# Second attention of a language-model tower: the norm's statistics of all batches in front of the loop, and score stacks of three slots

## The chip, the cores and the metric

The kernel runs on one core of one Trainium2 chip. The metric is device time in microseconds (us) of one execution. The engines are PE (TensorE; PEld its weight loads), DVE (VectorE), ACT (ScalarE), POOL (GpSimd) and SP (SyncE, which here only issues transfers).

## What is computed

A tower of two layers over 16 sequences of 256 tokens, width 256: an embedding, an attention and a mixture layer, then a second attention and a second mixture layer. Only the second attention is touched. With `h` of shape (16, 256, 256), 16 heads of 16 columns:

```python
h = h + _L1_attn_ref(_layernorm(h, axis=-1), ...)

mu = jnp.mean(x, axis=-1, keepdims=True)
var = jnp.var(x, axis=-1, keepdims=True)
xn = (x - mu) / jnp.sqrt(var + 1e-05) * ln_g + ln_b
q, k, v = ...                       # xn @ Wq + bq, and so on
p = (pe @ Wp).reshape(S, H, dh)
content = jnp.einsum('bihd,bjhd->bhij', q + u_bias, k)
pos = _relative_shift(jnp.einsum('bihd,jhd->bhij', q + v_bias, p))
attn = jax.nn.softmax((content + pos) * scale, axis=-1)
head = jnp.einsum('bhij,bjhd->bihd', attn, v).reshape(B, S, Dm)
return head @ Wo + bo
```

## The kernel before, in words

The second attention is `attention1_stage` (L1547 to L2043). One step handles one head of one sequence ("batch"); there are 16 x 16 = 256 steps and a lag of 62 behind them. Each engine has its own program, written by hand: a function `step(s, u, has)` lists what that engine does in step s for the head that is k steps old, and `steps` (L482) writes out the first 64 steps one by one, puts the next 192 in a loop of 6 rounds of 32 steps (two batches a round), and writes out the last 62. An engine executes in order, so a wait holds up all that follows on it.

A batch b is prepared in the 16 steps from s = 16 b on (`prepare` of each engine). In step 0 DVE takes mean and variance of the batch's two tiles of 128 tokens (L1979 `bn_stats`, L1983 `bn_aggr`, L1985). In step 1 ACT takes the square root (L1906). In step 2 DVE makes `rstd` and `shift` (L1989, L1991) and ACT writes the normed rows `a_xn` (L1912). In step 3 PE turns them (L1789), in step 4 ACT copies the result out (L1918, `a_x_full`) and POOL splits it into two fp16 parts, hi and lo (L1748, L1750, `a_xT`). In steps 5, 7 and 9 PE projects q, k and v (L512, 12 matmuls each, weights `a_wq`, `a_wk`, `a_wv`), and ACT and POOL take out and split q, q with the second bias ("qv") and k.

SP stores these parts to DRAM and loads them back stacked (`stack_load`, L1645): for one head the 64 partitions of `a_stack_q` hold q in four slots of 16 rows, hi and lo alternating, and those of `a_stack_k` hold k as hi, hi, lo, lo, so that one matmul over 64 rows gives the sum of all four products of the parts. Heads with even number use partitions 0 to 63, odd ones 64 to 127. Per batch and kind (qv, q, k) there are 8 loads of 64 KB, each into 16 partitions; `a_pstack`, for the position projection p, is loaded once. `load` (L1666) spreads them over two steps (qv) or four steps (q and k).

In each step of the steady state PE makes the position scores of one head (L1848, `a_pps`, 21 steps after the head's own) and the content scores of an earlier one (L1854, `a_sc`, 30 steps after). ACT or DVE, in turn, copies the position scores out (L1897, `a_raw`). SP writes them to DRAM (L1684) and reads them back shifted by one (L1691, `a_pos`). DVE adds them to the content scores and takes the row maximum (L2025, `a_neg`, `a_nmax`), ACT takes the exponential (L1942, `a_prob`), PE turns it (L1863, `a_tp`), ACT or DVE copies that (L1950, L2020, `a_pT`), and for four heads at a time PE multiplies by v (L1876, `a_ob`). The matmul `a_tp` of a step waits for the exponentials of the step before; the score matmuls of a step wait for `a_nmax` of two steps before.

ACT holds one table of functions at a time. Square root and exponential are in different tables, so an `ACT_TABLE_LOAD` stands in front of each change of function. Copies and the identity stand in both.

Of the kernel before, what the change touches and what calls it, by code (L numbers as in the profile page):

```python
# [9 lines left out]
ALU = mybir.AluOpType  # L10
ACT = mybir.ActivationFunctionType
AX = mybir.AxisListType

P = 128
B, T, C = 16, 256, 256
NT = B * T // P
# [4 lines left out]
class Count:  # L21
# [10 lines left out]
    def wait(self, engine):  # L32
        engine.wait_ge(self.sem, self.base + self.n)
# [116 lines left out]
EPS = 1e-5  # L150
# [1396 lines left out]
def attention1_stage(nc, a, h, w_dram, bias, v_bias, p_dram):  # L1547
# [10 lines left out]
    PV = LEAD + 5  # L1558
    TURN_O, PROJECT_O = 59, 61
    LAG = 62  # L1560
    assert PV + 3 + H - 1 < TURN_O
    dram = {n: nc.dram_tensor(f"a1_{n}", [B, 2, CK, P, T], FP16, kind="Internal").ap() for n in ("q", "qv", "k")}
    pos_dram = nc.dram_tensor("a1_pos", [2 * H, T * (T + 1)], FP32, kind="Internal").ap()
    with ExitStack() as ctx:
# [11 lines left out]
        nil = room.sb("nil", [P, 1])  # L1576
        rinv = room.sb("rinv", [P, 2, HH])
        identf = room.sb("identf", [P, P])
        st = room.sb("st", [P, 2, 6])
        mv = room.sb("mv", [P, 2, 2])  # L1580
        var = room.sb("var", [P, 2])
        root = room.sb("root", [P, 2])
        rstd = room.sb("rstd", [P, 2])
        shift = room.sb("shift", [P, 2])
        blank = room.sb("blank", [P, 1])
        xn = room.sb("xn", [P, 2, C])
        x_full = room.sb("x_full", [P, CK, T])
# [41 lines left out]
        y_summed, y_added = room.sem("y_summed"), room.sem("y_added")  # L1629
        block = ctx.enter_context(nc.Block())  # L1630

        def first(u, has, k):

            return has(k) and (u - k) % H == 0

        def item(u, k):

            v = (u - k) % U
            hd = v % H
            return v, hd // 2, slice(hd % 2 * R, hd % 2 * R + R)  # L1640

        def queries(t):
            return slice(t, T, 2)

        def stack_load(engine, src_of, dst, kind, k, n):  # L1645

            par, slot = 1 - k // 4, 3 - k % 4
            src = src_of(slot // 2 if kind in ("k", "p") else slot % 2)
            engine.dma_start(dst[par * R + slot * DH:par * R + (slot + 1) * DH, :, :].rearrange("p (k j) n -> p k (j n)", k=CK),
                             src.rearrange("k (two d j) t -> two d k (j t)", two=2, d=DH)[par]).then_inc(n, 16)  # L1650

        @block.sync
        def _(sp):
            sp.dma_start(o_bias[:, :], a["a1_bo"]).then_inc(b_loaded, 16)
            for i, n in enumerate(("q", "k", "v", "o")):
                for q in range(2):
                    sp.dma_start(w[n][q][:, :, :], w_dram[i, q]).then_inc(w_loaded, 16)
            for k in range(8):
                stack_load(sp, lambda q: p_dram[q], pstack, "p", k, p_loaded)

            def store(n, b):
                for ck in range(CK):
                    sp.dma_start(dram[n][bass.ds(b, 1), :, ck, :, :].rearrange("b q p t -> p (b q) t"),
                                 part[n][:, :, ck, :]).then_inc(stored[n], 16)

            def load(n, s, u, has, lag, parts):  # L1666

                if has(lag) and 0 <= (u - lag) % H < 8 // parts:
                    b = held(sp, has.per(lag, H))
                    c = (u - lag) % U // H  # L1670
                    at = (u - lag) % H * parts
                    if at == 0:
                        landed, freed = held(sp, b * 32 + 32), held(sp, b * H - H)
                        wait(sp, stored[n], landed)
                        wait(sp, p_ready if n == "qv" else s_ready, freed)
                    for k in range(at, at + parts):
                        stack_load(sp, lambda q: dram[n][bass.ds(b, 1), q].rearrange("b k p t -> (b k) p t"), stacks[n][c], n, k,
                                   loaded[n][c])

            def step(s, u, has):  # L1680
                if has(PRE + 1):
                    v = (u - PRE - 1) % U
                    wait(sp, p_taken[v % 2], has.per(PRE + 1, 2) + 1)
                    sp.dma_start(pos_dram[v, 0:T * (T + 1)].rearrange("(p n) -> p n", p=P),  # L1684
                                 raw[v % 4][:, :, :].rearrange("p t c -> p (t c)")).then_inc(p_out[v % 4], 16)
                if has(PRE + 4):
                    v = (u - PRE - 4) % U
                    landed = held(sp, has.per(PRE + 4, 4) * 16 + 16)
                    wait(sp, masked, s - PRE - 4 - 7)
                    sp.wait_ge(p_out[v % 4], landed)  # L1690
                    sp.dma_start(pos[v % 8][:, :],  # L1691
                                 pos_dram[v, T:T * (T + 1)].rearrange("(p n) -> p n", p=P)).then_inc(p_in[v % 8], 16)
                if first(u, has, STORE_Q):
                    b = held(sp, has.per(STORE_Q, H))
                    done = held(sp, b * 2 + 1)
                    wait(sp, q_split, done)
                    store("q", b)
                if first(u, has, STORE_QV):
                    b = held(sp, has.per(STORE_QV, H))
                    done = held(sp, b * 2 + 2)  # L1700
                    wait(sp, q_split, done)
                    store("qv", b)
                if first(u, has, STORE_K):
                    b = held(sp, has.per(STORE_K, H))
                    done = held(sp, b + 1)
                    wait(sp, k_split, done)
                    store("k", b)
                load("qv", s, u, has, LOAD, 4)
                load("q", s, u, has, LOAD + 2, 2)
                load("k", s, u, has, LOAD + 6, 2)  # L1710
            steps(sp, NH, LAG, step, U)
# [71 lines left out]
        def _(pe):  # L1783
# [47 lines left out]
            def step(s, u, has):  # L1831
                if has(PRE):
                    v = item(u, PRE)[0]
                    if isinstance(s, int) and s == PRE:
                        pe.wait_ge(p_loaded, 128)
                    if v % H == 0:
                        pe.wait_ge(loaded["qv"][v // H], (has.per(PRE, U) + 1) * 128)
                    wait(pe, p_taken[v % 2], has.per(PRE, 2))
                if has(LEAD):
                    v = item(u, LEAD)[0]  # L1840
                    if v % H == 0:
                        for n in ("q", "k"):
                            pe.wait_ge(loaded[n][v // H], (has.per(LEAD, U) + 1) * 128)
                    wait(pe, masked, s - LEAD - 1)
                for t in range(2):
                    if has(PRE):
# [52 lines left out]
        @block.scalar  # L1899
        def _(act):  # L1900
            def prepare(s, u, has):
                if first(u, has, 1):
                    b = has.per(1, H)
                    wait(act, var_ready, b + 1)
                    wait(act, shift_ready, b)
                    act.activation(root[:, :], var[:, :], ACT.Sqrt).then_inc(root_ready, 1)  # L1906
                if first(u, has, 2):
                    b = has.per(2, H)
                    wait(act, shift_ready, b + 1)
                    wait(act, x_turned, b)  # L1910
                    for t in range(2):
                        act.activation(xn[:, t, :], h[:, bass.ds(b * 2 + t, 1), :].rearrange("p o c -> p (o c)"), ACT.Identity,  # L1912
                                       bias=shift[:, t:t + 1], scale=rstd[:, t:t + 1]).then_inc(xn_ready, 1)
                if first(u, has, SPLIT_T + 1):
                    b = has.per(SPLIT_T + 1, H)
                    wait(act, x_turned, b + 1)
# [55 lines left out]
        @block.vector  # L1972
        def _(dve):
            def prepare(s, u, has):
                if first(u, has, 0):
                    b = has.per(0, H)
                    wait(dve, xn_ready, b * 2)
                    for t in range(2):
                        dve.bn_stats(st[:, t, :], h[:, bass.ds(b * 2 + t, 1), :].rearrange("p o c -> p (o c)")).then_inc(st_done, 1)  # L1979
                    wait(dve, st_done, b * 2 + 2)  # L1980
                    dve.memset(nil[:, :], 0.0)
                    for t in range(2):
                        dve.bn_aggr(mv[:, t, :], st[:, t, :]).then_inc(mv_done, 1)  # L1983
                    wait(dve, mv_done, b * 2 + 2)
                    dve.tensor_scalar(var[:, :], mv[:, :, 1], 1.0 + EPS, EPS * EPS, ALU.mult, ALU.add).then_inc(var_ready, 1)  # L1985
                if first(u, has, 2):
                    b = has.per(2, H)
                    wait(dve, root_ready, b + 1)
                    dve.reciprocal(rstd[:, :], root[:, :]).then_inc(rstd_ready, 1)  # L1989
                    wait(dve, rstd_ready, b + 1)  # L1990
                    dve.scalar_tensor_tensor(shift[:, :], mv[:, :, 0], -1.0, rstd[:, :], ALU.mult, ALU.mult).then_inc(shift_ready, 1)  # L1991
                if first(u, has, PROJECT_V + 1):
                    b = has.per(PROJECT_V + 1, H)
                    c = (u - PROJECT_V - 1) % U // H
# [682 lines left out]
```

## Time and profile before

| | |
|---|---|
| median of 3 runs | 2690.85 us (2687.72 to 2692.44) |
| the profiled execution's own time | 2698.37 us |
| its span | 2696.7 us |
| second attention in it | about 1074 to 1745 us |
| busy: PE, DVE, ACT, POOL | 74%, 60%, 51%, 38% of the span |

A timeline row reads: start (us from the span's start), duration in us of the instructions merged into it, engine, line, operation, what is written and read, number of instructions, and in brackets the idle time of the engine before it with what ended that. A row of waits reads: who waited for whom, total us, times, longest. A row of groups reads: line, engine, operation, count, then busy us and mean ns of one, then idle us before them with what ended it. [...]

### The profile page before, as it was taken

What the parts mean: (1) busy time and instruction counts of PE and PEld (TensorE: products, weight loads), DVE (VectorE), ACT (ScalarE), POOL (GpSimd) and SP (SyncE); (2) the same over time, 40 slices, a digit from 0 to 9 for tenths busy, and PEclk for the clock granted to TensorE, in tenths of its full rate; (3) what the DMA queues carried; (4) which work ended last, traced back from release to release, by engine and by line L of the source; (5) the groups of instructions that cost most, each with busy time, mean ns of one, the idle gap of its engine ahead of it and who ended that gap; (6) DMA issues with size and microseconds to landing.
All of it is one profiled execution on the core that took longest, in us unless ns stands there. A gap on an engine that the chain in (4) does not pass through costs nothing. (4 is left out here: it accounts for less than half of the span.)

```text
span 2696.7 us, 55736 instructions
## 1 busy us (share of the span) xinstructions
PE 2006.1 (74%) x16858; PEld 1507.0 (56%) x16858; DVE 1607.2 (60%) x6019; ACT 1376.8 (51%) x2616; POOL 1035.1 (38%) x747
## 2 busy tenths in 40 slices
PE   0005799962587776577877777659989999999999
PEld 0002355532346665344444444358878888888888
DVE  6988477766639997366666666585333333333346
ACT  0016599963466664376777677533233343433332
POOL 4001899975209997534433433024500000000054
PEclk9999599986697887688888889869999999999999
DMA  9913787740510000799999999501256666666633
GB/s 376 419 50 127 204 217 217 210 148 0 165 47 1 0 0 12 211 298 277 279 268 264 271 266 293 183 16 56 86 227 219 228 235 234 226 218 219 229 101 107
DMA packets 255666, 485.95 MB, mean 180 GB/s; under 512 B 30386, under 2 KB 135219, under 8 KB 242483
## 3 DMA queue, kind: packets, MB, share of 16 engines
q1 hardware_dynamic: 237874, 413.17, 48.5%
q0 software_dynamic: 17664, 71.32, 7.8%
q8 instruction: 52, 0.85, 0.1%
q14 instruction: 76, 0.61, 0.1%
HBM read 337.05 MB, written 147.32 MB: 180 GB/s over the span
## 5 line engine op out<-in xcount | busy, mean ns | idle before, releaser
L2377 POOL DMA_INDIRECT m_y<-m_y_sorted,m_slots x64 | 63.9, 998 | 668.8 <-issue 668.8
L2542 DVE SCALAR_TENSOR_TENSOR mb_full<-mb_u,mb_sg 128x512 f32<-128x512 f32 x152 | 105.3, 692 | 305.3 <-ACT mb_sg L2515 305.3
L1942 ACT ACTIVATE a_prob<-a_neg,a_nmax 128x256 f32<-128x256 f32 x512 | 233.3, 509 | 5.5 <-PE a_tp L1863 4.2
L512 PE MATMUL mb_g<-mb_xt,mb_wgu 128*128 128x256 f16 x1824 | 225.2, 274 | 8.1 <-DMA mb_wgu<-m_w_parts 5.5
L512 PE MATMUL mb_u<-mb_xt,mb_wgu 128*128 128x256 f16 x1824 | 224.5, 273 | 0.0
L869 ACT ACTIVATE a0a_prob<-a0a_neg,a0a_nmax 128x128 f32<-128x128 f32 (+1 forms) x512 | 202.4, 448 | 36.8 <-DVE a0a_nmax L928 20.3
L2025 DVE CUSTOM_DVE_ANT_0 a_neg<-a_sc,a_pos 128x256 f32<-128x256 f32 x512 | 191.9, 419 | 27.8 <-issue 25.7
L512 PE MATMUL mb_y<-mb_wdn,mb_act 128*128 128x256 f16 x1824 | 205.2, 273 | 0.0
L1863 PE MATMUL a_tp<-a_identf,a_prob 128*128 128x128 f32 x1024 | 183.5, 306 | 22.9 <-ACT a_prob L1942 22.7
L512 PEld LDWEIGHTS mb_g<-mb_xt,mb_wgu 128*128 128x128 f16 x1824 | 178.8, 98 | 29.6 <-issue 5.7
L512 PEld LDWEIGHTS mb_u<-mb_xt,mb_wgu 128*128 128x128 f16 x1824 | 178.8, 98 | 21.0
L512 PEld LDWEIGHTS mb_y<-mb_wdn,mb_act 128*128 128x128 f16 x1824 | 177.0, 98 | 19.8
L2515 ACT ACTIVATE mb_sg<-mb_g 128x512 f32<-128x512 f32 x152 | 90.7, 597 | 153.0 <-PE mb_u L512 153.0
L2545 DVE TENSOR_TENSOR mb_act<-mb_full,mb_act 128x512 f16<-128x512 f32 x152 | 105.3, 692 | 105.2 <-ACT mb_act L2519 105.2
L1863 PEld LDWEIGHTS a_tp<-a_identf,a_prob 128*128 128x128 f32 x1024 | 118.0, 151 | 86.9 <-issue 66.3
L214 PE MATMUL a0q_bank<-identb,a0q_xi 128*128 128x128 bf16 x64 | 8.3, 311 | 211.2 <-ACT a0q_xi L259 206.0
L928 DVE CUSTOM_DVE_ANT_0 a0a_neg<-a0a_sc,a0a_mask 128x128 f32<-128x128 f32 (+1 forms) x512 | 154.3, 351 | 17.1 <-PE a0a_sc L809 17.1
L2519 ACT CAST mb_act<-mb_full 128x512 f16<-128x512 f32 x152 | 93.9, 618 | 119.5 <-DVE mb_full L2542 119.5
L1848 PE MATMUL a_pps<-a_pstack,a_stack_qv 64*128 64x256 f16 x512 | 109.1, 300 | 61.7 <-DVE a_raw L1897 34.7
L1331 PE MATMUL f0s_t<-f_identf,f0s_prod 128*128 128x128 f32 x512 | 95.9, 364 | 75.3 <-POOL f0s_prod L1371 75.3
L819 PE MATMUL a0a_tp<-a0a_identf,a0a_prob 128*128 128x128 f32 x768 | 148.2, 304 | 0.7 <-ACT a0a_prob L869 0.4
L2020 DVE COPY a_pT<-a_tp 128x512 f32<-128x512 f32 x128 | 88.5, 691 | 95.6 <-PE a_tp L1863 75.8
(384 smaller groups left out, 5013.4 us busy)
## 6 DMA issues: line engine op xcount, KB each, us to landing
mb_wgu<-m_w_parts SPq DMA_DIRECT2D x38, 2048.0 KB, 8.8
a_pos<-a_raw SPq DMA_DIRECT2D x256, 257.0 KB, 5.0
a_pos<-a_pos SPq DMA_DIRECT2D x256, 256.0 KB, 4.8
emb_ring<-in_table SPq DMA_DIRECT2D x58, 866.5 KB, 10.7
mb_wdn<-m_w_parts SPq DMA_DIRECT2D x38, 1024.0 KB, 5.7
a0a_raw<-in_m_w POOLq DMA_DIRECT2D x24, 1024.0 KB, 8.2
m_w_parts<-a0a_part POOLq DMA_DIRECT2D x24, 1024.0 KB, 5.4
m_x_sorted<-f0q_zero SPq DMA_DIRECT2D x1, 9728.0 KB, 31.0
```

What stands on the lines that cost most here:

```text
L512: last = pe.matmul(out, stationary(s, k), moving(m, k), start=j == 0, stop=j == len(pairs) - 1)
L819: last = pe.transpose(tp[v % 2][:, k * P:(k + 1) * P], prob[v % 2][:, k * P:(k + 1) * P], identf[:, :])
L869: last = act.activation(prob[v % 2][:, rows_of[t]], neg[v % 4][:, rows_of[t]], ACT.Exp, bias=nmax[v % 4][:, t:t + 1], scale=-1.0)
L928: last = dve.tensor_tensor_reduce(out=neg[v % 4][:, rows_of[t]], in0=sc[v % 2][:, rows_of[t]], in1=other[:, rows_of[t]], scale=-DH ** -0.5 ...
L1331: last = pe.matmul(ps_t[v][:, c, :], prod[v][:, k, c * (PE_TOP // EC):(c + 1) * (PE_TOP // EC), :], identf[:, :], start=k == 0, stop=k == ...
L1848: ahead = pe.matmul(pps[v % 2][:, t * T:(t + 1) * T], stacks["qv"][v // H][rr, j, queries(t)], pstack[rr, j, :], start=True, stop=True)
L1863: last = pe.transpose(tp[v % 2][:, k * P:(k + 1) * P], prob[v % 2][:, k * P:(k + 1) * P], identf[:, :])
L1942: last = act.activation(prob[v % 2][:, t * T:(t + 1) * T], neg[v % 4][:, t * T:(t + 1) * T], ACT.Exp, bias=nmax[v % 4][:, t:t + 1], scale= ...
L2025: last = dve.tensor_tensor_reduce(out=neg[v % 4][:, t * T:(t + 1) * T], in0=sc[v % 2][:, t * T:(t + 1) * T], in1=pos[v % 8][:, t * T:(t + ...
L2519: act.copy(act_p[v][:, 0, 2 * j:2 * j + 2, :], full[j % 2][:, :, :]).then_inc(hi_done, 1)
L2542: dve.scalar_tensor_tensor(full[j % 2][:, :, :], pu[j % 2][:, :, :], 1.0 / WSCALE, sg[j % 2][:, :, :], ALU.mult, ALU.mult).then_inc(a_done, 1)
L2545: dve.tensor_tensor(act_p[v][:, 1, 2 * j:2 * j + 2, :], full[j % 2][:, :, :], act_p[v][:, 0, 2 * j:2 * j + 2, :], ALU.subtract).then_inc(l ...
```

## The change

Two edits of the same stage. First, the statistics of the norm are taken in front of the loop: those of batch 0 (tiles 0 and 1) in step 0 as before, those of all other tiles (30 of them) in step 4, with one square root over 30 columns in step 5 and one `rstd` and `shift` in step 6. The per-batch statistics, square roots, `rstd` and `shift` of batches 1 to 15 go. The write of `a_xn` stays where it is and picks its two columns of `rstd` and `shift` by the batch number. Second, the stacks have three slots in place of four: the product of lo by lo is left out, a matmul runs over 48 rows in place of 64, and each kind has 6 loads a batch in place of 8 (two steps of three for qv, three steps of two for q and k).

```diff
+    SLOTS = 3
+    LOADS = 2 * SLOTS
...
-        st = room.sb("st", [P, 2, 6])
-        mv = room.sb("mv", [P, 2, 2])
...
+        st = room.sb("st", [P, NT, 6])
+        mv = room.sb("mv", [P, NT, 2])
...
+        norms = [(0, slice(0, 2)), (4, slice(2, NT))]
+
...
-            return v, hd // 2, slice(hd % 2 * R, hd % 2 * R + R)
+            return v, hd // 2, slice(hd % 2 * R, hd % 2 * R + SLOTS * DH)
...
-            par, slot = 1 - k // 4, 3 - k % 4
+            par, slot = 1 - k // SLOTS, SLOTS - 1 - k % SLOTS
...
-            for k in range(8):
+            for k in range(LOADS):
                 stack_load(sp, lambda q: p_dram[q], pstack, "p", k, p_loaded)
...
-                if has(lag) and 0 <= (u - lag) % H < 8 // parts:
+                if has(lag) and 0 <= (u - lag) % H < LOADS // parts:
...
-                load("qv", s, u, has, LOAD, 4)
+                load("qv", s, u, has, LOAD, SLOTS)
...
-                if first(u, has, 1):
-                    b = has.per(1, H)
-                    wait(act, var_ready, b + 1)
-                    wait(act, shift_ready, b)
-                    act.activation(root[:, :], var[:, :], ACT.Sqrt).then_inc(root_ready, 1)
+                for i, (at, tiles) in enumerate(norms):
+                    if isinstance(s, int) and s == at + 1:
+                        act.wait_ge(var_ready, i + 1)
+                        act.activation(root[:, tiles], var[:, tiles], ACT.Sqrt).then_inc(root_ready, 1)
                 if first(u, has, 2):
                     b = has.per(2, H)
-                    wait(act, shift_ready, b + 1)
+                    wait(act, shift_ready, 1 if isinstance(b, int) and b == 0 else 2)
...
-                                       bias=shift[:, t:t + 1], scale=rstd[:, t:t + 1]).then_inc(xn_ready, 1)
+                                       bias=shift[:, bass.ds(b * 2 + t, 1)], scale=rstd[:, bass.ds(b * 2 + t, 1)]).then_inc(xn_ready, 1)
...
-                    for t in range(2):
-                        dve.bn_stats(st[:, t, :], h[:, bass.ds(b * 2 + t, 1), :].rearrange("p o c -> p (o c)")).then_inc(st_done, 1)
-                    wait(dve, st_done, b * 2 + 2)
...
+                for i, (at, tiles) in enumerate(norms):
+                    if isinstance(s, int) and s == at:
+                        for n in range(tiles.start, tiles.stop):
+                            dve.bn_stats(st[:, n, :], h[:, n, :]).then_inc(st_done, 1)
+                        dve.wait_ge(st_done, tiles.stop)
+                        dve.memset(nil[:, :], 0.0)
+                        for n in range(tiles.start, tiles.stop):
+                            dve.bn_aggr(mv[:, n, :], st[:, n, :]).then_inc(mv_done, 1)
+                        dve.wait_ge(mv_done, tiles.stop)
+                        dve.tensor_scalar(var[:, tiles], mv[:, tiles, 1], 1.0 + EPS, EPS * EPS, ALU.mult, ALU.add).then_inc(var_ready, 1)
+                    if isinstance(s, int) and s == at + 2:
+                        dve.wait_ge(root_ready, i + 1)
+                        dve.reciprocal(rstd[:, tiles], root[:, tiles]).then_inc(rstd_ready, 1)
```

What PE waits for before a stack's first use falls with the loads, from 128 to 96. Two lines are added in front, so lines of the changed kernel stand 2 to 4 higher.

On ACT, at the step in the middle of a round of the loop where the square root stood, before:

```order
L1897 COPY a_raw<-a_pps 128x2x256
L499 REGISTER_ALU
L1906 ACT_TABLE_LOAD
L1906 ACTIVATE a_root<-a_var 128x2
L1942 ACT_TABLE_LOAD
L1942 ACTIVATE a_prob<-a_neg,a_nmax 128x256 x2
L1950 COPY a_pT<-a_tp 128x512
L1912 ISA
L1912 ACTIVATE a_xn<-h,a_shift,a_rstd 128x256
```

and in the changed kernel:

```order
L1901 COPY a_raw<-a_pps 128x2x256
L1945 ACTIVATE a_prob<-a_neg,a_nmax 128x256 x2
L1953 COPY a_pT<-a_tp 128x512
L1915 ISA
L1915 REGISTER_ALU
L1915 ACTIVATE a_xn<-h,a_shift,a_rstd 128x256
```

The square root and both table loads are gone from between the copy and the exponentials; each `a_xn` has one register instruction more.

On ACT at the start of the stage, batch 0 being prepared, before:

```order
L1906 ACT_TABLE_LOAD
L1906 ACTIVATE a_root<-a_var 128x2
L1912 ACTIVATE a_xn<-h,a_shift,a_rstd 128x256 x2
L1918 COPY a_x_full<-a_job 128x512
L1923 ACTIVATE a_q_full<-a_job 128x512
L1928 ACTIVATE a_k_full<-a_job 128x512
L1906 ACTIVATE a_root<-a_var 128x2
```

and in the changed kernel:

```order
L1909 ACT_TABLE_LOAD
L1909 ACTIVATE a_root<-a_var 128x2
L1915 ACTIVATE a_xn<-h,a_shift,a_rstd 128x256 x2
L1921 COPY a_x_full<-a_job 128x512
L1909 ACTIVATE a_root<-a_var 128x30
L1926 ACTIVATE a_q_full<-a_job 128x512
L1931 ACTIVATE a_k_full<-a_job 128x512
```

The second square root has moved up past the copies of q and k of batch 0, and has 30 columns.

## Rows read from the trace of the kernel before

**Rows 1.** Stretches from one square root to the next (batches 2, 6, 7, 8)

```profile
core 0: us, PE busy (x) PEld busy (x) DVE busy (x) ACT busy (x) POOL busy (x), PEclk, DMA share, GB/s
1128.56:1163.60 35.04, 27.01 (x240) 15.78 (x239) 24.34 (x102) 27.61 (x58) 13.17 (x12) 0.88 1.03 304
...
1282.64:1318.42 35.78, 28.60 (x264) 17.26 (x256) 25.01 (x100) 28.45 (x60) 15.38 (x14) 0.94 0.96 275
1318.42:1360.86 42.44, 32.10 (x264) 18.77 (x256) 26.21 (x106) 28.67 (x61) 15.38 (x14) 0.82 0.97 279
1360.86:1396.82 35.96, 28.64 (x256) 17.70 (x256) 24.78 (x100) 28.46 (x61) 15.38 (x14) 0.89 0.94 270
```

**Rows 2.** Waits from 1200 to 1600 us, the last two those of SP's queue

```profile
PE a_tp L1863 <- ACT a_prob L1942: 14.4, 12, 1.9
...
SPq L1684 <- DVE a_raw L1897: 56.0, 41, 3.1
...
SPq L1690 <- DMA a_pos<-a_raw: 0.7, 2, 0.5
```

**Rows 3.** Groups of instructions: the table loads of the stage

```profile
L1906 ACT ACT_TABLE_LOAD x15 | 19.2, 1283 | 52.0 <-DVE a_var L1985 29.8 <-PEq L1247 22.1
L1942 ACT ACT_TABLE_LOAD x15 | 19.2, 1283 | 0.3
```

**Rows 4.** ACT's timeline, batch 7 (square root in the middle of a round)

```profile
1316.53 0.59 ACT L1897 COPY a_raw<-a_pps 128x512 f32<-128x512 f32 x1
1317.13 1.28 ACT L1906 ACT_TABLE_LOAD   x1
...
1319.94 0.91 ACT L1942 ACTIVATE a_prob<-a_neg,a_nmax 128x256 f32<-128x256 f32 x2
...
1321.22 1.09 ACT L1912 ACTIVATE a_xn<-h,a_shift,a_rstd 128x256 f32 x2
...
1325.58 0.59 ACT L1918 COPY a_x_full<-a_job 128x512 f32<-128x512 f32 x1
```

**Rows 5.** DVE's timeline, the same step

```profile
1316.56 0.74 DVE L1979 BATCH_NORM_STATS2 a_st<-h 128x6 f32 x2
```

**Rows 6.** PE's timeline, the same batch

```profile
1319.26 0.28 PE L1848 MATMUL a_pps<-a_pstack,a_stack_qv 64*128 64x256 f16 x1 [0.50 <-DVE a_nmax L2025]
...
1320.90 0.80 PE L1863 MATMUL a_tp<-a_identf,a_prob 128*128 128x128 f32 x4 [1.24 <-ACT a_prob L1942]
1322.36 1.11 PE L1789 MATMUL a_job<-a_identf,a_xn 128*128 128x128 f32 x4 [0.66 <-ACT a_xn L1912]
...
1328.58 2.74 PE L512 MATMUL a_job<-a_xT,a_wq 128*128 128x256 f16 x12 [1.08 <-POOL a_xT L1750]
```

**Rows 7.** PE's timeline, batch 6 (first steps of a round of the loop)

```profile
1285.19 0.65 PE L1863 MATMUL a_tp<-a_identf,a_prob 128*128 128x128 f32 x4 [1.28 <-ACT a_prob L1942]
1286.65 0.69 PE L1789 MATMUL a_job<-a_identf,a_xn 128*128 128x128 f32 x4 [0.81 <-ACT a_xn L1912]
...
1292.47 1.48 PE L512 MATMUL a_job<-a_xT,a_wq 128*128 128x256 f16 x12 [1.44 <-POOL a_xT L1750]
```

**Rows 8.** PE's timeline, the output projection of a batch before

```profile
1267.97 1.49 PE L512 MATMUL a_job<-a_wo,a_aT 128*128 128x256 f16 x12 [2.17 <-POOL a_aT L1779]
```

**Rows 9.** DVE's timeline at the start of the stage (batch 0)

```profile
1074.36 0.75 DVE L1979 BATCH_NORM_STATS2 a_st<-h 128x6 f32<-128x256 f32 x2 [0.32 <-PEq L1247]
1075.16 0.18 DVE L1983 BATCH_NORM_AGGREGATE a_mv<-a_st 128x2 f32<-128x6 f32 x1
...
1075.25 0.15 DVE L1983 BATCH_NORM_AGGREGATE a_mv<-a_st 128x2 f32<-128x6 f32 x1
...
1076.07 0.16 DVE L1991 SCALAR_TENSOR_TENSOR a_shift<-a_mv,a_rstd 128x2 f32<-128x2 f32 x1
```

**Rows 10.** ACT's timeline at the start of the stage

```profile
1086.02 0.60 ACT L1923 ACTIVATE a_q_full<-a_job 128x512 f32<-128x512 f32 x1 [6.80 <-PE a_job L512]
```

**Rows 11.** SP's timeline at the start of the stage

```profile
1098.03 3.75 SPq L1649 DMA_DIRECT2D a_stack_qv<-a_qv  x8
```

More of the change, by code:

```diff
@@ L1578, in attention1_stage @@
         identf = room.sb("identf", [P, P])
-        st = room.sb("st", [P, 2, 6])
-        mv = room.sb("mv", [P, 2, 2])
[L1581 to L1584, printed above, removed]
+        st = room.sb("st", [P, NT, 6])
+        mv = room.sb("mv", [P, NT, 2])
+        var = room.sb("var", [P, NT])
+        root = room.sb("root", [P, NT])
+        rstd = room.sb("rstd", [P, NT])
+        shift = room.sb("shift", [P, NT])
         blank = room.sb("blank", [P, 1])
@@ L1834, in step @@
                     if isinstance(s, int) and s == PRE:
-                        pe.wait_ge(p_loaded, 128)
+                        pe.wait_ge(p_loaded, LOADS * 16)
                     if v % H == 0:
-                        pe.wait_ge(loaded["qv"][v // H], (has.per(PRE, U) + 1) * 128)
+                        pe.wait_ge(loaded["qv"][v // H], (has.per(PRE, U) + 1) * LOADS * 16)
                     wait(pe, p_taken[v % 2], has.per(PRE, 2))
@@ L1842, in step @@
                         for n in ("q", "k"):
-                            pe.wait_ge(loaded[n][v // H], (has.per(LEAD, U) + 1) * 128)
+                            pe.wait_ge(loaded[n][v // H], (has.per(LEAD, U) + 1) * LOADS * 16)
                     wait(pe, masked, s - LEAD - 1)
@@ L1974, in prepare @@
             def prepare(s, u, has):
-                if first(u, has, 0):
-                    b = has.per(0, H)
-                    wait(dve, xn_ready, b * 2)
-                    for t in range(2):
-                        dve.bn_stats(st[:, t, :], h[:, bass.ds(b * 2 + t, 1), :].rearrange("p o c -> p (o c)")).then_inc(st_done, 1)
-                    wait(dve, st_done, b * 2 + 2)
[L1981 to L1991, printed above, removed]
+                for i, (at, tiles) in enumerate(norms):
[11 more added lines that the diff above has]
+                        dve.reciprocal(rstd[:, tiles], root[:, tiles]).then_inc(rstd_ready, 1)
+                        dve.wait_ge(rstd_ready, i + 1)
+                        dve.scalar_tensor_tensor(shift[:, tiles], mv[:, tiles, 0], -1.0, rstd[:, tiles], ALU.mult, ALU.mult)\
+                            .then_inc(shift_ready, 1)
                 if first(u, has, PROJECT_V + 1):
```

## The prediction

> **What bounds the kernel now.** I first cut the second attention into stretches from one square root to the next [rows 1]. They alternate: about 36 us, then about 43 us, since every second one holds the jump back of the loop. In none is an engine full: ACT, on which the square root stands, is busy 28.5 of 35.78 us, PE 28.6. So no sum of busy times sets the pace; a chain of waits does. One resource does stand near its limit: the DMA engines' share is 0.94 to 0.97, and 1.03 in the stretch of batch 2. There 304 GB/s were moved, elsewhere 270 to 279.
>
> Then the waits from 1200 to 1600 us [rows 2]. PE waits 14.4 us for ACT's exponentials. SP, which issues the transfers, waits 56 us for DVE's copies but only 0.7 us for a transfer to land. So transfers are dense, yet in the loop engines hardly wait for them.
>
> Then the place itself, in batch 7. ACT ends a copy at 1317.12, loads the square root's table, takes the root, loads the exponential's table, and goes on with exponentials at 1319.94 [rows 4]: 2.82 us in which it does nothing for the heads. On DVE the statistics begin at 1316.56, ahead of the score work [rows 5]. PE executes in order and pays for both: it idles 0.50 us for DVE's row maximum, 1.24 us for the exponentials and 0.66 us for the normed rows [rows 6], and after these pauses the same transposes take longer: 0.80 us for `a_tp` against 0.65, 1.11 us for turning `a_xn` against 0.69 in batch 6 [rows 6, 7]. The lower level of the clock is also seen in the projection of q: 2.74 us in batch 7, 1.48 us in batch 6 [rows 6, 7]. The granted clock averages 0.82 over the first stretch and 0.94 over the other [rows 1].
>
> **The square roots.** Each row of table loads counts 15 [rows 3]. One load for the first root and one for the first exponential remain; 28 loads of 1283 ns go, 35.9 us of ACT. That is not the gain: only what PE waits for counts. There are 14 batches, 2 to 15, whose root falls between exponentials.
>
> In the middle of a round (batches 5, 7, ... 15) the three waits of PE add up to 0.50 + 1.24 + 0.66 = 2.40 us. In the changed kernel `shift` is ready long before, DVE goes straight on to the score work, and ACT takes its exponentials at about 1317.13, so all three should vanish. With them goes part of the low clock: (0.80 - 0.65) + (1.11 - 0.69) = 0.57 us. That makes 3.0 us a batch; `a_x_full`, at 1325.58 [rows 4], the split by POOL and the projection of q all come that much earlier. The waits for POOL's split (1.08 us in batch 7) grow, but their end moves with the rest. 6 batches x 3.0 = 18.0 us.
>
> At the start of a round (batches 4, 6, ... 14) PE is late anyway, and two waits remain to be saved: 1.28 + 0.81 = 2.09 us [rows 7]. 6 x 2.09 = 12.5 us.
>
> Batches 2 and 3 run where the transfers already fill their engines (share 1.03 [rows 1]). I give them only what fewer loads free, below: 2 x 1.3 = 2.6 us.
>
> [...] ACT is back at exponentials 2.82 us after its copy, root included [rows 4]. [...]
>
> **The loads.** 6 of 24 loads of 64 KB go per batch, 393 KB. At the 304 GB/s of the densest stretch that is 1.3 us of transfer time. Bounds: nothing, if they ran in gaps; 2.8 us, if each costs what its issue took when eight were issued in a row, 3.75 / 8 = 0.47 us [rows 11]. I take 1.3, since shares near 1 leave few gaps. No row isolates one such load. [...]
>
> SP's issue time shrinks too, but SP waits for engines [rows 2], so it counts nothing in the loop. The matmuls go over 48 rows instead of 64 but still stream 256 columns; no row has 48, the nearest are 0.28 us over 64 rows and 12 matmuls over 128 rows in 1.48 us [rows 6, 7], no longer for twice the rows: nothing. The additional register instruction in front of each `a_xn` stands where ACT no longer waits: nothing.
>
> **The start of the stage.** The statistics of 30 tiles now run on DVE right after batch 0's `shift`, which ends at 1076.23. A pair of `bn_stats` took 0.75 us and the second `bn_aggr` began 0.09 us after the first [rows 9]: 30 x 0.375 = 11.2 us and 30 x 0.09 = 2.7 us, with 0.5 us for variance and root, so until about 1090.7. DVE was idle there. But ACT's second root waits for it in step 5, and behind it in ACT's order stands `a_q_full` of step 6, which ran at 1086.02 [rows 10]. So q's copy is 4.7 us late; behind it wait PE's projection of k and all of POOL's splits, on which the stores and loads of the first stacks depend. The first eight loads took 3.75 us to issue [rows 11]; two fewer give 0.9 back. Loss: 3.8 us, up to 6.5 if each `bn_aggr` takes its own 0.18 us. That batch 1 needs no statistics saves nothing, for POOL is late.
>
> **The pressure on the transfers.** Two stretches of the loop, 35.78 + 42.44 = 78.2 us, hold 35.78 x 0.96 + 42.44 x 0.97 = 75.5 us of full share [rows 1]. After the change they would last 78.2 - 5.1 = 73.1 us and hold 75.5 - 2.6 = 72.9. That is a share of 1.00, under the 1.03 that was reached, but without room, and some waits for landed positions must come. Bounds for the 12 batches of the loop: nothing, and all that exceeds the loads' own gain, (2.55 - 1.3) x 12 = 15 us. I take 0.4 us a batch, 5 us, nearer to nothing because SP waited only 0.7 us for landings [rows 2].
>
> **Sum.** 18.0 + 12.5 + 2.6 - 3.8 - 5 = 24.3 us. On the profiled execution, 2698.4 us, that gives 2674.1; it ran 7.5 us above the median of the runs, 2690.85, so the forecast for the median is 2667.
>
> **The rivals.**
> - *The transfers set the pace.* Then the loop gets only what the loads free: 14 x 1.3 - 3.8 = 14.4 us, 2676 us, and down to nothing if the loads cost less. For it: share 0.94 to 1.03. Against: SP's 0.7 us.
> - *The clock stays up.* If without the pauses PE projects q at 1.48 in place of 2.74 us in the six batches in the middle of a round, 6 x 1.26 = 7.6 us more: 2659. For it: in batch 6 it did. Against: PE still pauses ahead of that projection, longer than now.
> - *The clock falls (slower).* That pause grows from 1.08 us to some 2.6, since PE arrives early and POOL's split takes as long as ever. A pause of 2.17 us ahead of the output projection left it at 1.49 us, the upper level [rows 8]; no row shows one of 2.6. If the clock falls there in every batch, the projections of q, k and v take 3 x 1.26 = 3.8 us more: 14 x 3.8 less the 6 x 1.26 paid already is 45.6 us, against a gain of 24.3 less 6 x 0.57 = 20.9: 24.7 us slower, 2716. It decides where more than half of the batches pay it.
> - *Nothing moves.* If what ACT and DVE save is only waited for at the next transfer or split, the loss at the start stays: 2695.
>
> **How the numbers follow.** Forecast 0.58, transfers 0.16, clock up 0.10, clock down 0.08, nothing 0.08. About 0.2%, 5.4 us, is what a measurement of this kernel can tell from no change. Faster: the forecast, the clock up and most of the transfers' case, 0.81. Same: the rest of that case and most of the last, 0.09. Slower: the clock down and a start that costs 6.5 us with nothing gained, 0.10. The range takes in the transfers' case with loads at 0.6 us, 2687, and at the other end the clock up without the pressure term and with 2 us more in each of batches 2 and 3, 2650; about 0.8 of the chance lies within.
>
> **What would show it.** Right: two `ACT_TABLE_LOAD` in the stage; PE's waits for exponentials and normed rows gone at steps 2 and 3; pairs of stretches of about 74 us; `a_q_full` of batch 0 near 1090.7; a DMA share near 1.00. Wrong: pairs still near 78 us with DVE or SP waiting for landings (transfers); a projection of q at 2.74 us in nearly all batches, with k and v slow as well (clock down); a start more than 6.5 us later.

## The result, and the profile after

The changed kernel took 2628.8 us (median of 4 runs, 2627.2 to 2633.4) beside 2691.6 us before: a ratio of 0.9771, 95% interval 0.9753 to 0.9789, 62.9 us less. The forecast was 2667, 24.3 us less, and the range ended at 2650. The direction was right; well over half of the gain was not in the sum.

The stretches of the changed kernel, cut from one write of `a_xn` to the next; columns as in [rows 1]:

```profile
1131.20:1165.40 34.20, 28.55 (x230) 16.48 (x232) 22.35 (x90) 25.29 (x56) 13.18 (x12) 0.82 0.98 306
...
1301.00:1335.16 34.16, 27.77 (x264) 16.98 (x256) 24.23 (x97) 25.72 (x59) 15.38 (x14) 0.95 0.96 302
1335.16:1369.31 34.15, 27.64 (x260) 16.95 (x256) 24.00 (x95) 25.70 (x59) 15.39 (x14) 0.95 0.98 304
```

The alternation of [rows 1], 36 and 43 us, is gone: a batch takes 34.15 us, at the start of a round of the loop and in its middle alike. A pair takes 68.3 us where I had forecast 74. The waits from 1200 to 1600 us (total, times, longest):

```profile
PE a_job L512 <- POOL a_xT L1754: 31.2, 12, 2.7
PE a_job L512 <- POOL a_aT L1783: 26.5, 12, 2.3
...
PE a_tp L1867 <- ACT a_prob L1945: 1.9, 8, 0.3
PE a_pps L1852 <- DMA a_stack_qv<-a_qv: 0.6, 2, 0.4
ACT a_raw L1901 <- DMA a_pos<-a_raw: 15.6, 12, 2.8
SPq L1694 <- DMA a_pos<-a_raw: 0.6, 1, 0.6
```

Of the 30 table loads of the stage two are left, and PE's wait for exponentials fell from 14.4 us [rows 2] to 1.9; both were forecast. Waits for landings did come, on ACT, but PE is hardly reached by them (0.6 us). PE's timeline in a batch of the changed kernel, to be held against [rows 6]:

```profile
1335.82 0.66 PE L1867 MATMUL a_tp<-a_identf,a_prob 128*128 128x128 f32 x4
1336.38 0.65 PE L1793 MATMUL a_job<-a_identf,a_xn 128*128 128x128 f32 x4
...
1342.20 2.74 PE L512 MATMUL a_job<-a_xT,a_wq 128*128 128x256 f16 x12 [2.58 <-POOL a_xT L1754]
```

The pauses ahead of the first two are gone, and both run at the upper level of the clock (0.66 and 0.65 us; the granted clock was 1.00 in them). The pause for POOL's split grew from 1.08 to 2.58 us, and the projection of q behind it is slow (2.74 us at the lower level; the granted clock was 0.50 in it). In the traces the granted clock has these two values and no other.

What I had not looked at is the jump back of the loop. Rows of the kernel before, around the first jump (DVE, then PE, then ACT):

```profile
1273.81 0.08 DVE L2025 DVE_READ_ACCUMULATOR2_ANT a_nmax<- 128x1 f32 x1
1278.35 0.06 DVE L2014 MEMSET a_nil<- 128x1 f32 x1 [4.46 <-issue]
...
1279.91 0.39 PE L1848 MATMUL a_pps<-a_pstack,a_stack_qv 64*128 64x256 f16 x1 [4.98 <-DVE a_raw L1897]
...
1281.35 1.28 ACT L1906 ACT_TABLE_LOAD   x1 [4.98 <-DVE a_var L1985]
```

DVE stands still for 4.46 us and waits for nothing that the profile shows ("issue"). PE waits 4.98 us for DVE's next copy, and ACT waits as long for the variance that DVE computes behind the stall. It comes at each of the five jumps back, 20.0 us of DVE in all. After the change, at the same place:

```profile
1263.73 0.42 DVE L2027 CUSTOM_DVE_ANT_0 a_neg<-a_sc,a_pos 128x256 f32<-128x256 f32 x1
1263.75 0.06 DVE L2016 MEMSET a_nil<- 128x1 f32 x1
```

There is no pause at all. One more row that differs between the profiles of the two kernels is that of the queue of instructions (packets, MB, share); before, then after:

```profile
q14 instruction: 76, 0.61, 0.1%
```

```profile
q14 instruction: 49, 0.40, 0.1%
```

In the traces 75 of the 76 and all of the 49 are of 8192 bytes. Five of them lie between one jump and the next before, none after; and inside each of the five stalls of before exactly one packet starts (at 1276.02 us inside the stall that ends at 1278.35).

The start of the stage, on DVE and ACT:

```profile
1077.41 9.89 DVE L1981 BATCH_NORM_STATS2 a_st<-h 128x6 f32<-128x256 f32 x30
...
1087.44 1.99 DVE L1985 BATCH_NORM_AGGREGATE a_mv<-a_st 128x2 f32<-128x6 f32 x29
...
1089.67 0.23 ACT L1909 ACTIVATE a_root<-a_var 128x30 f32<-128x30 f32 x1 [9.20 <-DVE a_var L1987]
1089.81 0.58 ACT L1926 ACTIVATE a_q_full<-a_job 128x512 f32<-128x512 f32 x1
```

The copy of q comes at 1089.81 where I had put 1090.7. This run reaches the stage 1.26 us later, so that it is 2.5 us late against [rows 10], not 4.7.

### The profile page after: what moved, and what is told of

It is laid out like the page before. It is cut to its first block and busy times, and to the rows that moved or that the text cites. A ratio compares the mean times of both kernels' runs of the same rounds, so it can differ in the third digit from the quotient of the medians.

```text
span 2631.7 us, 55428 instructions
## 1 busy us (share of the span) xinstructions
PE 1970.5 (75%) x16857; PEld 1491.3 (57%) x16858; DVE 1595.8 (61%) x5963; ACT 1337.0 (51%) x2574; POOL 1035.1 (39%) x747
## 3 DMA queue, kind: packets, MB, share of 16 engines
q1 hardware_dynamic: 233170, 406.74, 46.8%
## 5 line engine op out<-in xcount | busy, mean ns | idle before, releaser
L1867 PE MATMUL a_tp<-a_identf,a_prob 128*128 128x128 f32 x1024 | 173.9, 294 | 3.9 <-ACT a_prob L1945 3.7
L1867 PEld LDWEIGHTS a_tp<-a_identf,a_prob 128*128 128x128 f32 x1024 | 111.4, 145 | 61.9 <-issue 50.5
L819 PE MATMUL a0a_tp<-a0a_identf,a0a_prob 128*128 128x128 f32 x768 | 142.2, 295 | 0.7 <-ACT a0a_prob L869 0.4
L1331 PEld LDWEIGHTS f0s_t<-f_identf,f0s_prod 128*128 128x128 f32 x512 | 87.8, 267 | 80.3 <-POOL f0s_prod L1371 49.7
L124 DVE TENSOR_REDUCE emb_part<-emb_ring 128x1 f32<-128x1733 f32 x58 | 113.5, 1958 | 29.7 <-DMA emb_ring<-in_table 28.1
```

The source lines that it names most:

```text
L124: dve.tensor_reduce(part[:, n:n + 1], ring[:, n % RING, :], AX.X, ALU.max, apply_absolute_value=True).then_inc(reduced, 1)
L819: last = pe.transpose(tp[v % 2][:, k * P:(k + 1) * P], prob[v % 2][:, k * P:(k + 1) * P], identf[:, :])
L1331: last = pe.matmul(ps_t[v][:, c, :], prod[v][:, k, c * (PE_TOP // EC):(c + 1) * (PE_TOP // EC), :], identf[:, :], start=k == 0, stop=k == ...
L1867: last = pe.transpose(tp[v % 2][:, k * P:(k + 1) * P], prob[v % 2][:, k * P:(k + 1) * P], identf[:, :])
```

## The experiments

### First theories: what the loop holds

**Eight loads again** (only the norm's part of the change is left):

```diff
-    SLOTS = 3
+    SLOTS = 4
```

> The changed kernel with four slots and eight loads again; only the norm's part of the change is left. Theory A (DVE's loop body got short: its jump back no longer waits for instructions; the rest of the gain is the square roots' chain): DVE still runs without idle time named issue of 3 to 4.5 us at the jump, about 49 packets on the instruction queue, and the time is 2630 to 2640 us. Rival B (the stall at the jump went because fewer loads leave room for transfers): the 3 to 4.5 us come back in most rounds, 2645 to 2665. Rival C (the square roots alone, no matter what the loop holds): 2630 to 2640 like A.

Measured: 2638.5 us, ratio to the kernel before 0.9802 (0.9773 to 0.9831), no stall, 50 packets. 9.7 us slower than with six loads; in the profiled runs the lag grows up to batch 6 and then stays, a pair taking 68.3 us as with six. So six loads help where the stage fills, and in the loop they are worth nothing. B falls.

**A longer loop:** 23 memsets more in DVE's loop.

```diff
+                if not isinstance(s, int) and first(u, has, 0):
+                    for k in range((12, 11)[u // H]):
+                        at = u // H * 32 + k
+                        dve.memset(fill[:, at:at + 1], 0.0)
```

> The changed kernel with 23 memsets of one column more in DVE's loop body (12 and 11 ahead of its two batches), 278 instructions as before in place of 255; about 0.06 us each, 1.4 us a round. Theory A: the jump back waits for instructions again, idle time named issue of 3 to 4.5 us ahead of DVE's first memset in most of six rounds, some 75 packets on the instruction queue, stretches alternate again, 2650 to 2670 us. Rivals B and C: only the memsets themselves, at most 6 x 1.4 = 8 us, 2629 to 2637, constant stretches.

Measured: 2628.6 us (0.9769, 0.9744 to 0.9795), no stall, 49 packets. Theory A, that the loop had become short enough, is wrong: at its old length it runs without a stall.

**The square roots back**, alone:

```diff
+                if first(u, has, 1) and not (isinstance(s, int) and s == 1):
+                    act.activation(again[:, :], var[:, 0:2], ACT.Sqrt)
```

> The changed kernel with a square root of two columns on ACT in each of batches 1 to 15, at the place of the earlier one, into a tile that nobody reads and waiting for nothing; so 14 pairs of table loads are back and DVE's loop body stays at 255. Theory A: the chain's part alone comes back, 20 to 30 us by the sum of the prediction (30.5 for 12 batches, less where the end is set by transfers), 2648 to 2660 us, and no stall at the jump. Rival C: nearly the whole gain goes, 2675 to 2692, with the stall at the jump.

Measured: 2672.4 us (0.9929, 0.9902 to 0.9956), no stall, 49 packets. 43.6 us over the changed kernel for 14 batches, 3.1 each: more than A's 30, less than C's whole. PE in a batch of it:

```profile
1361.03 0.65 PE L1868 MATMUL a_tp<-a_identf,a_prob 128*128 128x128 f32 x4 [1.56 <-ACT a_prob L1948]
1362.49 1.11 PE L1794 MATMUL a_job<-a_identf,a_xn 128*128 128x128 f32 x4 [0.81 <-ACT a_xn L1918]
...
1368.70 2.74 PE L512 MATMUL a_job<-a_xT,a_wq 128*128 128x256 f16 x12 [1.07 <-POOL a_xT L1755]
```

These are the pauses and the slow turning of [rows 6]. The pauses are here in every batch, the slow turning (1.08 to 1.12 us) in 11 of 14.

**Six loads alone**, on the kernel before (three slots and the counts that follow from them, as in the diff of the change; the product of lo by lo is left out).

> The kernel before with three slots and six loads alone; square roots and DVE's loop body of 278 instructions stay. Theory A: the stall at the jump stays, instruction packets about 76, time 2675 to 2692 us. Rival B: the stall goes with the loads, 2650 to 2670.

Measured: 2688.6 us (0.9984, 0.9970 to 0.9998), the five stalls (14.8 us in all), 74 packets. The loads are worth some 4 us here.

### Second theory: where the loop stands

Left over was a stall that belongs neither to the loads, nor to the roots, nor to the loop's length. The changed kernel's longer start also moves the loop on in DVE's program, by 40 instructions. The next four runs move it and nothing else (k is 10, 40, 88 and 40):

```diff
+                if isinstance(s, int) and s == 7:
+                    for k in range(40):
+                        dve.memset(fill[:, k:k + 1], 0.0)
```

> The kernel before with 10 memsets of one column on DVE in step 7, ahead of the loop; the loop's own instructions are the same, and only their place in DVE's program moves on by 10. Theory P (place): instructions come in packets of 8 KB, and in the kernel before such a packet ends some 24 of DVE's records after the loop's start (there the second idle time named issue stands, ahead of a_var), so that the loop touches four packets and each jump back waits for the first; moved on by 10 it still does: stalls of 3 to 4.5 us, the second one some 10 records earlier than before, about 76 instruction packets, 2685 to 2697 us. Rival N (the stall belongs to the statistics in the loop or to ACT's table loads, wherever the loop stands): the same time, the second idle time ahead of a_var as before.

Measured: 2701.5 us (1.0031, 1.0016 to 1.0046), 75 packets. The stall stays, 3.0 to 3.4 us long. The second one, 1.0 and 1.1 us ahead of `a_var` in two of five rounds before, now stands ahead of `a_raw`, ten of DVE's records earlier as expected, in all five rounds and 2.1 to 3.0 us long. That length was not foreseen, and the time lies above the 2685 to 2697 us expected. The trace also shows how far apart the packets of a round are: counted from the one inside the stall, the fourth of each of the five rounds starts 128 of DVE's records behind the third, and the fifth 128 to 132 behind the fourth (in the kernel before these distances are 111 to 133).

```profile
1275.63 0.06 DVE L2018 MEMSET a_nil<- 128x1 f32 x1 [3.39 <-issue]
...
1278.54 0.69 DVE L1898 COPY a_raw<-a_pps 128x512 f32<-128x512 f32 x1 [2.08 <-issue]
```

> The kernel before with 40 such memsets in step 7; square roots, statistics and eight loads stay. Theory P: the loop now starts some 16 records into a packet, its 336 records a round fit into three packets; no idle time of 3 to 4.5 us at the jump, about 49 instruction packets, stretches of about 37.5 us without alternation as in the run with the roots back, 5 jumps x 4.4 us less: 2664 to 2678 us. Rival N: stalls as before, 2685 to 2697.

Measured: 2675.6 us (0.9943, 0.9926 to 0.9960), 17.8 us less than before with 40 instructions **more**; no stall, 50 packets. What was not foreseen is that the batches of a round still differ by some 2 us (36.0 and 38 us). The first memset behind the jump:

```profile
1268.56 0.42 DVE L2029 CUSTOM_DVE_ANT_0 a_neg<-a_sc,a_pos 128x256 f32<-128x256 f32 x1
1268.59 0.06 DVE L2018 MEMSET a_nil<- 128x1 f32 x1
```

> The changed kernel with 88 such memsets in step 7 (some 5 us of DVE where it has little to do), so that its loop starts where that of the kernel before did, 128 instructions further on. Theory P: stalls of 3 to 4.5 us at the five jumps back, some 75 instruction packets, though the loop has only 312 records a round and no square root: 2640 to 2658 us. Rival N: 2628 to 2634, no stall.

Measured: 2650.9 us (0.9842, 0.9822 to 0.9862), 22 us over the changed kernel; 74 packets, and the stall, without any root or statistics in the loop:

```profile
1263.13 0.08 DVE L2031 DVE_READ_ACCUMULATOR2_ANT a_nmax<- 128x1 f32 x1
1266.64 0.06 DVE L2020 MEMSET a_nil<- 128x1 f32 x1 [3.43 <-issue]
```

> The changed kernel with 40 such memsets in step 7. Theory P: the loop starts some 56 records into a packet and ends at 56 + 312 = 368, still three packets of 128: no stall, about 49 instruction packets, 2626 to 2634 us. That is also the bound for what the memsets themselves cost. Rival N: the same.

Measured: 2631.9 us (0.9776, 0.9758 to 0.9794), no stall, 49 packets. So the 40 memsets cost some 3 us at most, and of the 22 us of the run before at least 19 are the place. Theory P stands, N falls. Counted and worked out from the traces, the mean over five rounds:

```
kernel              DVE records   packets   jump to jump   median
                    a round       a round   us             us
before              336           5         79.3           2691
before, 10 on       336           5         81.4           2701.5
before, 40 on       336           0         74.4           2675.6
six loads alone     336           5         78.5           2688.6
after               312           0         68.3           2628.8
after, long loop    335           0         68.3           2628.6
after, 40 on        312           0         68.6           2631.9
after, 88 on        312           5         72.3           2650.9
roots back          312           0         74.4           2672.4
roots back, 88 on   312           5         75.1           2676.0
```

Inside the loop the instruction queue moves only in kernels whose DVE stalls at the jump (in the written-out steps it moves in all of them), and in each of the 25 stalls of the five kernels that have them exactly one packet starts. As an estimate, from the distances of 128 records in the run with ten memsets in front, a packet holds 128 of DVE's records. In the kernel before the second idle time stands 24 records behind the loop's start, with ten memsets in front 14 behind it. If a packet ends there, the loop starts at the 104th place of one: 336 records from there on touch four packets, from the 16th place on three. Worked out like this, every kernel of the table with five packets a round touches four, every one with none three.

### Do the two parts add?

Both at once in the changed kernel: the roots back, and 88 memsets.

> The changed kernel with both: the square roots back in 14 batches on ACT, and 88 memsets of one column on DVE in step 7, so that its loop starts where that of the kernel before did. Theory P with roots at 43.6 us (measured alone) and the place at about 20 us (measured alone): if the two add, 2672.4 + 20 = 2692 us; if the stall at the jump hides part of the roots' wait, as the prediction assumed for batches at the start of a round (2.1 in place of 3 us, 6 batches, some 5 us less), 2685 to 2690. A rival by which one of the two contains the other: below 2680.

Measured: 2676.0 us (0.9938, 0.9919 to 0.9957): the five stalls are there (3.39 us in the row below), but are worth 3.6 us instead of 22, which is no more than these runs can tell from nothing. The rival by which one of the two contains the other, below 2680 us, came true. ACT and DVE at the jump:

```profile
1276.34 1.28 ACT L1913 ACT_TABLE_LOAD   x1
...
1278.25 0.06 DVE L2023 MEMSET a_nil<- 128x1 f32 x1 [3.39 <-issue]
```

The root that waits for nothing loads its table while DVE stalls. In the kernel before it could not: it waited for `a_var`, which DVE computes behind the stall, so stall, statistics, two table loads and `a_xn` followed each other. From here to the run with six loads alone, which has the statistics in the loop, are another 12.7 us. The order of the rows shows how this comes about; no run has the waiting root without the statistics, or the statistics without it.

### What PE waits for now

**The second root later**, behind the copies of q and k:

```diff
-        norms = [(0, slice(0, 2)), (4, slice(2, NT))]
+        norms = [(0, 1, slice(0, 2)), (4, 9, slice(2, NT))]
```

> The changed kernel with the square root of 30 columns on ACT in step 9, behind the copies of q and k of batch 0, and rstd and shift in step 10; the statistics stay where they are. By the prediction's step on the start (q's copy late): the copy of q of batch 0 no longer waits 9.2 us for the variance, the first heads come some 2.5 us earlier as in the kernel before, 2625 to 2628 us. If the first transfers set the start's end anyway: 2628 to 2631.

Measured: 2627.5 us (0.9769, 0.9756 to 0.9783). That lies in the first range, but the 1.3 us are less than can be told from nothing.

**Steps moved**, with that root:

```diff
-    SPLIT_T, PROJECT_Q, PROJECT_K, PROJECT_V = 3, 5, 7, 9
+    SPLIT_T, PROJECT_Q, PROJECT_K, PROJECT_V = 2, 5, 7, 9
...
-    TURN_O, PROJECT_O = 59, 61
-    LAG = 62
+    TURN_O, PROJECT_O = 59, 62
+    LAG = 63
...
-                if first(u, has, 2):
-                    b = has.per(2, H)
+                if first(u, has, 1):
+                    b = has.per(1, H)
```

> The root in step 9 as in the run before, and two steps moved, which the statistics in front of the loop allow: the write of xn and its turning on PE one step earlier (1 and 2), and the output projection one step later (62), so that POOL's splits of x and of a have a step of about 2.1 us more before PE wants them. If PE's two pauses for POOL (2.58 and 2.25 us a batch in the changed kernel) and the low clock after the first (1.26 us) set the pace: up to 14 x 5 = 70 us less. If the transfers set it (share 0.98 from 1200 to 1600 us), a stretch can't fall below 34.14 x 0.98 = 33.5 us, 14 x 0.6 = 9 us less: 2615 to 2622. If another chain does: 2626 to 2632.

Measured: **2592.7 us** (0.9631, 0.9618 to 0.9645), 36 us less than the changed kernel, the fastest of all and about half of the 70 us that both pauses and the low clock would have given. A batch takes 31.8 us, below the 33.5 that I had given as the least the transfers allow. The stretch from 1300 to 1400 us:

```profile
1300.00:1400.00 100.00, 85.55 (x808) 52.28 (x800) 75.58 (x295) 81.28 (x179) 49.45 (x46) 0.98 1.02 325
```

**One of the two moves**, that of `a_xn` and its turning:

> The run before with the output projection back in step 61; only the write of xn and its turning stand one step earlier, and the root in step 9. The wait for POOL's split of x was 31.2 us of PE's time from 1200 to 1600 us in the changed kernel and 5.2 with both moves; the wait for the split of a 26.5 and nothing. If each pause is worth its own length and the low clock behind the first falls away too: 12 batches x (2.2 + 1.26) = 41 us in the end, nearly all of the 35 us of the run before, 2590 to 2600 us. If only the two together let PE run on (what the one gives is waited for at the other): 2615 to 2627 us.

Measured: 2619.6 us (0.9725, 0.9701 to 0.9749), 9 us of the 36. PE in a batch of it:

```profile
1333.89 1.48 PE L512 MATMUL a_job<-a_xT,a_wq 128*128 128x256 f16 x12 [0.82 <-POOL a_xT L1754]
...
1352.15 2.74 PE L512 MATMUL a_job<-a_wo,a_aT 128*128 128x256 f16 x12 [2.25 <-POOL a_aT L1783]
```

q is at the upper level now (granted clock 1.00), but in most batches the output projection, behind the pause that is left, has gone to the lower (0.50) for all or part of its time: 1.78 to 2.75 us in 14 of 16 batches (in the changed kernel it took 1.48 us in nearly every batch). So part of what the one move gives is lost at the other place; with both pauses gone q and the output projection are at 1.48 us in nearly every batch. The output projection's move alone was not run.

## Why the prediction was wrong

Read upward from the changed kernel: roots 43.6 us (2628.8 to 2672.4), the loop's place 3.6 (to 2676.0), the statistics back in the loop 12.7 (to 2688.6; this step also drops the 88 memsets and the longer start), the loads 3.9 (to 2692.6, before in that series): 63.8 of the 62.9 measured. The medians of before moved by some 4 us between series, so the smaller two are rough. The shares depend on the order. With the place first it is 17.8 us (2693.4 to 2675.6), and 46.8 are left for the change itself (2675.6 to 2628.8), nearly twice the 24.3 forecast. So even without the jump the time would have come to some 2645 us, below the range.

Two steps failed: the jump, put at nothing, and the size of the square roots' term. Against the 38.6 us that the sum lacked stand 17.8 for the place, 13.1 for the roots, 5 for the pressure on the transfers and 1.3 each for the loads and the start, 38.5; that it comes out so closely is luck, since several of them are uncertain by a few us.

- **"That the stretches alternate since every second one holds the jump"** was seen and then left unpriced: this step failed first. The profile of before had the row, 4.46 us of "issue" on DVE at 1278.35, and the odd row of queue 14, and [rows 3] showed 29.8 us of ACT idle for `a_var`, most of it behind the jump. It was taken as given, since the change does not touch the jump; but it moves the loop in DVE's program, and by luck to a place where the rounds show no packets. Stall and what stood behind it are 16.3 us in the first of the two orders above; the place alone is 17.8 us in the kernel before, 19 to 22 in the changed one.
- **The square roots:** the mechanism was right, the sum too small, 30.5 us against 43.6. For a batch in the middle of a round 3.0 us was near the 3.1 measured. The 2.09 at the start of a round was too low: with the stall gone PE is no longer "late anyway". And batches 2 and 3 were given nothing for the roots because transfers were taken to fill their engines (share 1.03); with the roots back, from the write of `a_xn` of batch 2 to that of batch 4 are 77.4 us (1133.87 to 1211.27), in the changed kernel 67.1 (1131.20 to 1198.26).
- **The pressure on the transfers**, 5 us: not there. With eight loads the loop keeps its 34.1 us; a share of 0.98 was no limit, since 1.02 was reached with the steps moved.
- **The loads**, 2.6 us for batches 2 and 3 and nothing net in the loop: right in kind, low in size (3.9 us on the kernel before, 9.7 on the changed one).
- **The start**, 3.8 us lost: 2.5 in the trace, 1.3 when undone (not told from nothing). `bn_stats` took 0.33 us each and `bn_aggr` 0.07, not 0.375 and 0.09.
- **The clock:** the projection of q is at 2.74 us in nearly every batch, so "the clock stays up" fell; k's stays at 1.47 us, so "the clock falls" came true for one projection of three. "Transfers set the pace" and "nothing moves" fell.

The low clock at the start of a round was also given nothing, from the two transposes of [rows 7]. The next one in the kernel before ran at the lower level (granted clock 0.50); in the changed kernel, at the same place, it does not (1.00):

```profile
1287.81 1.11 PE L1863 MATMUL a_tp<-a_identf,a_prob 128*128 128x128 f32 x4
```

```profile
1268.94 0.66 PE L1867 MATMUL a_tp<-a_identf,a_prob 128*128 128x128 f32 x4
```

What stays open: the runs show at which places of the loop packets come in each round, not what DVE holds of its program between them; nor do they show why PE's loop, with 1147 records a round (512 matmuls, 512 weight loads, 123 of its sequencer) to DVE's 312, has no packets in the rounds of the changed kernel. What the roots cost in batches 2 and 3 is only known as that difference of 10.3 us between two profiled executions.

## What to carry to other kernels

In a loop, look at the engine's first instruction behind the jump: idle time put down to "issue", with packets on the instruction queue in every round, was here a cost of the loop's place (3.2 to 4.5 us at each jump), and 40 instructions ahead of the loop removed it from one kernel, 88 brought it into the other. Before pricing a change by its waits, ask also what it moves in each engine's program, and price a stall together with what is queued behind it. Here the one pause taken away moved the clock's dip to the next pause in most batches (9 us gained, against 36 with both): try the pair.

## What was not expected of the hardware

- 40 additional instructions ahead of a loop made it 17.8 us faster; 88 made another 22 us slower.
- A DMA share near 1 did not mean full: 272 GB/s at 0.95 before, 305 at 0.98 after, 325 at 1.02 with the steps moved (1200 to 1600 us each). With eight loads again it is 312 at 0.99, so the mix of transfers is not what made the difference: the engine time per byte, the share over the rate, fell by about a tenth from the first of these runs to the last.
- The same output projection behind nearly the same pause ran at 1.49 us (2.17 us of pause, [rows 8]) and at 2.74 us (2.25 us, the last run): the length of the pause alone does not decide.
